# Macaron attention on eight cores: the first four heads score from unsummed, unsplit rotary products of the keys

**Trace summary.** How to read it: one execution, slowest core, us unless ns; L and a number is a source line. 1 busy time by engine, 2 the same in 40 slices (tenths; PEclk the granted TensorE clock), 3 DMA queues, 4 the chain that set the end, 5 groups by cost and what they waited for, 6 DMA issues and landing times.

```text
span 171.2 us, 3088 instructions; the slowest of 8 cores (167.1 to 171.2 us)
## 1 busy us (share of the span) xinstructions
PE 154.9 (90%) x1033; PEld 131.2 (77%) x1033; DVE 116.4 (68%) x349; ACT 65.2 (38%) x144; POOL 77.4 (45%) x94
## 2 busy tenths in 40 slices
PE   7799987799655989999899999999999999998990
PEld 2258775665344979899799999999999999998570
DVE  1664784699938854676977889977667776634532
ACT  3046435433254470425336134256243433335020
POOL 5452856098395190308699706599723000000200
PEclk9999995589975555899999999999999999999999
DMA  3899960014999519972462694471876000000001
GB/s 50 219 233 287 289 237 2 0 44 104 241 236 215 157 19 251 248 173 64 125 131 56 147 200 104 117 176 32 183 154 141 2 4 0 0 4 0 0 0 34
DMA packets 12853, 20.02 MB, mean 117 GB/s; under 512 B 2347, under 2 KB 8598, under 8 KB 12837
## 3 DMA queue, kind: packets, MB, share of 16 engines
q1 hardware_dynamic: 12837, 19.82, 48.3%
HBM read 8.93 MB, written 2.43 MB: 66 GB/s over the span
## 4 chain that ended last, share of the span: by engine, by line
PE 65%; DVE 15%; POOL 7%; DMA 5%; issue 4%; SPq 1%; ACT 1%; DVEq 0%; POOLq 0%
PE PS L1062 22%; PE PS L1025 8%; PE PS L1000 7%; PE PS L1079 6%; DVE rt L739 5%; PE PS L986 5%; PE PS L1041 3%; PE PS L894 3%; DVE early L768 3%; DMA X<-in_x 2%; DMA KS<-parts_k 2%; DVE rt L750 2%; POOL parts_q L461 2%; POOL ws L420 1%; PE PS L1047 1%
## 5 line engine op out<-in xcount | busy, mean ns | idle before, releaser
L1062 PE MATMUL PS<-early,XN 128*128 128x264 f32 (+7 forms) x256 | 47.3, 320 | 0.0
L768 DVE TENSOR_TENSOR early<-PS,early 128x231 f32<-128x231 f32 (+6 forms) x112 | 32.8, 293 | 11.6 <-PE PS L1011 5.8
L1062 PEld LDWEIGHTS PS<-early,XN 128*128 128x128 f32 x256 | 38.7, 196 | 2.0
L457 POOL TENSOR_TENSOR rt<-rt 128x512 f32<-128x512 f32 (+1 forms) x22 | 23.3, 1080 | 18.6 <-DVE rt L739 18.6
L1000 PE MATMUL PS<-QS,KS 128*128 128x264 f32 (+7 forms) x128 | 29.0, 332 | 1.7 <-DMA KS<-parts_k 1.7
L593 ACT ACTIVATE early<-PS 128x496 f32<-128x496 f32 (+1 forms) x48 | 21.0, 503 | 16.4 <-PE PS L1025 16.4
L1000 PEld LDWEIGHTS PS<-QS,KS 128*128 128x128 f32 x128 | 22.5, 218 | 2.4 <-issue 2.1
L739 DVE SCALAR_TENSOR_TENSOR rt<-PS,b_all,rope_k 128x512 f32<-128x512 f32 x32 | 22.2, 743 | 1.9 <-PE PS L986 1.6
L461 POOL TENSOR_TENSOR parts_k<-rt,parts_k 128x512 f32<-128x512 f32 x14 | 18.0, 1305 | 4.9 <-ACT parts_k L570 4.9
L579 ACT ACTIVATE early<-PS 128x264 f32<-128x264 f32 x16 | 6.2, 390 | 36.4 <-PE PS L1011 36.4
L1025 PE MATMUL PS<-QB,KB 67*128 67x264 f32 (+7 forms) x128 | 18.7, 291 | 0.4 <-DVE QB L783 0.4
(11 more groups left out here) (108 smaller groups left out, 211.6 us busy)
## 6 DMA issues: line engine op xcount, KB each, us to landing
KS<-parts_k SPq DMA_DIRECT2D x64, 128.0 KB, 2.9
q_scratch<-parts_q SPq DMA_DIRECT2D x16, 132.0 KB, 2.5
QS<-q_scratch SPq DMA_DIRECT2D x8, 264.0 KB, 4.0
rope_k<-in_rope_k SPq DMA_DIRECT2D x2, 1024.0 KB, 14.4
QB<-q_scratch SPq DMA_DIRECT2D x4, 264.0 KB, 4.8
rt<-in_w SPq DMA_DIRECT2D x4, 256.0 KB, 6.6
rope_q<-in_rope_q SPq DMA_DIRECT2D x1, 528.0 KB, 11.4
X<-in_x SPq DMA_DIRECT2D x2, 256.0 KB, 4.3
```

Source lines behind the costliest of these rows:

```text
L457: pool.tensor_tensor(place[:, 2 * half, :], place[:, 2 * half, :], place[:, 3 - 2 * half, :], ALU.add).then_inc(sums_ready, 1)
L768: dve.tensor_tensor(place, PS[:, bank_of(h, part), start:start + cols_of(b)], place, ALU.max).then_inc(max_steps, 1)
L1062: done = pe.matmul(PS[:, Y_BANK, b * PITCH:NQ], XN[:, b, :], PT[:, h % 2, col:col + cols_of(b)], start=(b == 0), stop=(b == PARTS[2][-1][0]))
```

**Old kernel.**

| what | before |
|---|---|
| median of 3 runs | 173.53 us |
| the profiled execution: own time, span of its slowest core | 173.03 us, 171.2 us |
| PE, DVE, POOL, ACT busy | 154.9, 116.4, 77.4, 65.2 us |
| first products of queries (DVE, L739) begin | 32.05 us |
| key products of the unit (0, 2) (DVE, L739) end | about 39.5 us |
| sums and rests of that unit on DVE (L750, L754) end | about 44.1 us |
| 16 DMAs KS<-parts_k of heads 0 to 3 (SPq, L368) begin, end | 43.4, about 53.5 us |
| second scores of heads 2, 3, 4 begin | 71.87, 78.90, 87.15 us |
| granted TensorE clock, share of full: 44 to 50, 50 to 68, 68 to 74, 74 to 116 us | 0.94, 0.50, 0.85, 1.00 |
| PE busy of each 6 us: 44 to 50, 50 to 56, 56 to 62, 62 to 68, 80 to 86 us | 3.00, 4.17, 5.19, 6.00, 5.25 |

**Task.**

```python
# x: (2, 1024, 128); 16 heads of 64; ffn is a gated square-ReLU layer with a token shift
x = x + 0.5 * ffn(layernorm(x))
x = x + attention(layernorm(x))          # causal
x = x + 0.5 * ffn(layernorm(x))

def attention(x):
    q = (x @ wq.T + bq) as heads;  k = (x @ wk.T + bk) as heads;  v = (x @ wv.T + bv) as heads
    q, k = q * cos + rotate(q) * sin, k * cos + rotate(k) * sin     # rotary, pairs (even, odd)
    scores = q @ k.T / 8, masked above the diagonal
    return softmax(scores) @ v  -> (tokens, 1024) @ wo.T + bo
```

**Change tried.** For the four heads of quad 0, the keys are neither summed nor split. Their four rotary products go by DMA from `rt` straight into KS, 32 partitions each, and the queries, summed by GpSimd but not split, go straight into QS, each half twice (`RAW_QUERIES`). The 128-row contraction then does the sum, and `first_scores` of these heads is a plain fp32 matmul; `second_scores` of these heads uses only the three rows of KB and QB that carry the maximum, over the same columns. ScalarE's copies of the keys, the DVE's sums and rests and the DRAM round of quad 0's queries fall away. The keys of a head go in eight DMAs for heads 0 and 1 (two chunks of 512), in four for heads 2 and 3. The order of the units becomes (0, 1), (0, queries), (0, 2), (1, queries), (1, 1), (1, 2). Quad 1's first key unit is written over the buffer of quad 0's queries, so its products wait until those queries are stacked for all four heads; its second one is written over `rt` and waits for all stacked keys. On VectorE, head 0's maximum stands ahead of these two units, and the second one's products are in the loop's first round. The value products of quads 2 and 3 move ahead, into other banks, and the store and reload of x moves to SyncE's start.

```diff
-FIRST_BANKS = (MAX_BANK, PROJ_BANK, Y_BANK)
-
-
-FIRST_UNITS = [(g, u) for g in range(2) for u in range(UNITS)]
-FIRST_FILLS = 2 * len(FIRST_UNITS)
-QUICK_UNIT = (0, 2)
-
-UNIT_AT = {QUAD * g - 7 + u: (g, u) for g in range(2, QUADS) for u in range(UNITS)}
+
+RAW_HEADS = QUAD
+RAW_QUERIES = (0, 1, 1, 0)
+
+UNIT_ORDER = [(0, 1), (0, UNIT_Q), (0, 2)] + [(g, u) for g in range(1, QUADS) for u in range(UNITS)]
+
+FIRST_BANKS = (MAX_BANK, PROJ_BANK, Y_BANK, MAX_BANK, PROJ_BANK, Y_BANK, MAX_BANK, PROJ_BANK,
+               Y_BANK, PROJ_BANK, Y_BANK, PROJ_BANK)
+FIRST_FILLS = len(FIRST_BANKS)
+FIRST_UNITS = UNIT_ORDER[:5]
+
+
+UNIT_AT = {0: (1, 2)} | {QUAD * g - 7 + u: (g, u) for g in range(2, QUADS) for u in range(UNITS)}
...
+        def unit_place(quad, unit):
+
+            cols = slice(0, unit_cols(unit))
+            if (quad, unit) == (0, UNIT_Q):
+                return parts_k[:, 1, 2:4, :].rearrange("p a (b n) -> p (a b) n", n=CHUNK)[:, :, cols]
+            if (quad, unit) == (1, UNIT_Q):
+                return PT[:, 1, 0:4 * NQ].rearrange("p (a n) -> p a n", n=NQ)
+            if (quad, unit) == (1, 1):
+                return parts_k[:, 1, :, CHUNK:S]
+            return rt[:, 0 if quad == 0 and unit == 1 else 1 if quad == 0 else unit_no(quad, unit) % 2, :, cols]
...
+            def stack_raw_queries(h, part):
+
+                rows, source = slice(HALF * h, HALF * (h + 1)), unit_place(0, UNIT_Q)[:, 2 * part, :]
+                for a in range(4):
+                    if RAW_QUERIES[a] == part:
+                        sp.dma_start(QS[HALF * a:HALF * (a + 1), h, :].bitcast(F32),
+                                     source[rows, :]).then_inc(raw_queries_loaded[h], 16)
+
+            def stack_raw_chunk(h, c, a):
+                rows, cols = slice(HALF * h, HALF * (h + 1)), slice(c * CHUNK, (c + 1) * CHUNK)
+                sp.dma_start(KS[HALF * a:HALF * (a + 1), h, cols].bitcast(F32),
+                             rt[rows, c, a, :]).then_inc(raw_keys_loaded[h][c], 16)
+
+            def stack_raw_keys(h):
+
+                rows = slice(HALF * h, HALF * (h + 1))
+                for a in range(4):
+                    sp.dma_start(KS[HALF * a:HALF * (a + 1), h, :].rearrange("p (c n) -> p c n", c=CHUNKS).bitcast(F32),
+                                 rt[rows, :, a, :]).then_inc(raw_keys_loaded[h][0], 16)
+
+            for half in range(2):
+                sp.wait_ge(products_ready, 4 * unit_no(0, 1) + 2 * half + 2)
+                for h in range(2):
+                    for a in (2 * half, 2 * half + 1):
+                        stack_raw_chunk(h, 0, a)
+            for part in range(2):
+                sp.wait_ge(first_sums_ready, part + 1)
+                for h in range(2):
+                    stack_raw_queries(h, part)
+            for half in range(2):
+                sp.wait_ge(products_ready, 4 * unit_no(0, 2) + 2 * half + 2)
+                for h in range(2):
+                    for a in (2 * half, 2 * half + 1):
+                        stack_raw_chunk(h, 1, a)
+            for h in range(2, RAW_HEADS):
+                for part in range(2):
+                    stack_raw_queries(h, part)
+                stack_raw_keys(h)
...
-                sp.wait_ge(part_rests_ready, 2 * pool_units(g, UNIT_Q))
+                sp.wait_ge(part_rests_ready, 2 * rounded_units(g, UNIT_Q))
...
+            def sum_first_queries():
+
+                place = unit_place(0, UNIT_Q)
+                for half in range(2):
+                    pool.wait_ge(products_ready, 4 * unit_no(0, UNIT_Q) + 4)
+                    pool.tensor_tensor(place[:, 2 * half, :], place[:, 2 * half, :], place[:, 3 - 2 * half, :],
+                                       ALU.add).then_inc(first_sums_ready, 1)
...
+            sum_first_queries()
+            for unit in FIRST_UNITS[3:]:
+                rotate(*unit)
             for h in range(H):
                 if h - 1 in UNIT_AT:
                     rotate(*UNIT_AT[h - 1])
-                if ACT_COPIES <= h + 2 < H:
+                if RAW_HEADS <= h + 2 < H:
...
-            def copy_keys(h):
-
-                act.wait_ge(k_loaded[h % K_RING], 16 * 4 * (h // K_RING + 1))
-                act.activation(KB[0:DK, h % K_RING, :], KS[0:DK, h % K_RING, :], ACT.Copy).then_inc(keys_copied, 1)
...
-            for unit in FIRST_UNITS[:-2]:
-                round_unit(*unit)
-            copy_keys(0)
             begin_max(0)
-            round_unit(*FIRST_UNITS[-2])
-            copy_keys(1)
+            round_unit(1, UNIT_Q)
             begin_max(1)
             for h in range(H):
                 exponentials(h)
                 if h + 2 < H:
                     begin_max(h + 2)
-                if h + 2 < ACT_COPIES:
-                    copy_keys(h + 2)
                 if h == 0:
-                    round_unit(*FIRST_UNITS[-1])
+                    round_unit(1, 1)
...
+                if half == 0:
+                    if (g, u) == (0, 2):
+
+                        dve.wait_ge(weight_rests_ready, QUADS)
+                    elif (g, u) == (1, 1):
+
+                        for h in range(RAW_HEADS):
+                            dve.wait_ge(raw_queries_loaded[h], 16 * 4)
+                    elif (g, u) == (1, 2):
+
+                        for h in range(RAW_HEADS):
+                            for c in range(2 if h < 2 else 1):
+                                dve.wait_ge(raw_keys_loaded[h][c], 16 * 4)
+                    elif n >= unit_no(2, 1):
+                        dve.wait_ge(part_rests_ready, 2 * rounded_units(*UNIT_ORDER[n - 2]))
                 dve.wait_ge(filled, fill + 1)
                 what = half if u == UNIT_Q else 2 + half
                 table = rope_q[:, :, :] if u == UNIT_Q else rope_k[:, :, (u - 1) * CHUNK:u * CHUNK]
                 for k in range(2):
-                    dve.scalar_tensor_tensor(out=rt[:, n % 2, 2 * half + k, cols], in0=PS[:, fill_bank(fill), cols],
+                    dve.scalar_tensor_tensor(out=place[:, 2 * half + k, :], in0=PS[:, fill_bank(fill), cols],
                                              scalar=b_all[:, g, what:what + 1], in1=table[:, 2 * half + k, :],
...
-            def rotate_quickly():
-
-                g, u = QUICK_UNIT
-                n, cols = unit_no(g, u), slice(0, unit_cols(u))
-                place = rt[:, n % 2, :, cols]
-                for half in range(2):
-                    dve.wait_ge(products_ready, 4 * n + 4)
-                    dve.tensor_tensor(place[:, 2 * half, :], place[:, 2 * half, :], place[:, 3 - 2 * half, :],
-                                      ALU.add).then_inc(quick_sums_ready, 1)
-                for half in range(2):
-                    dve.wait_ge(part_heads_ready, 2 * n + half + 1)
-                    dve.tensor_tensor(unit_parts(g, u, 2 + half), place[:, 2 * half, :],
-                                      unit_parts(g, u, half), ALU.subtract).then_inc(quick_rests_ready, 1)
...
             for unit in FIRST_UNITS[:-1]:
                 for half in range(2):
                     products(*unit, half)
-                if unit == QUICK_UNIT:
-                    rotate_quickly()
             dve.wait_ge(mask_loaded, 64)
             for part in range(3):
                 maximum(0, part)
             products(*FIRST_UNITS[-1], 0)
             reduce_max(0)
+            maximum(1, 0)
             shift_rows(0)
-            maximum(1, 0)
             maximum(1, 1)
             products(*FIRST_UNITS[-1], 1)
...
-                if part == 0:
-                    pe.wait_ge(k_loaded[slot], 16 * 4 * (h // K_RING + 1))
-                    pe.wait_ge(q_loaded[h // QUAD % 2], 16 * 3 * (h // Q_RING + 1))
+                keys, queries = KS[:, slot, :], QS[:, h % Q_RING, :]
+                if h < RAW_HEADS:
+
+                    keys, queries = keys.bitcast(F32), queries.bitcast(F32)
+                    if part == 0:
+                        pe.wait_ge(raw_queries_loaded[h], 16 * 4)
+                    if part == 0 or part == 1 and h < 2:
+                        pe.wait_ge(raw_keys_loaded[h][part], 16 * 4)
+                elif part == 0:
+                    pe.wait_ge(k_loaded[slot], key_loads(h))
+                    pe.wait_ge(q_loaded[h // QUAD % 2], 16 * 3 * ((h // QUAD + 1) // 2))
                 if n >= SCORE_BANKS:
 
                     pe.wait_ge(exps_ready, n - SCORE_BANKS + 1)
                 for k, (b, start) in enumerate(PARTS[part]):
-                    pe.matmul(bank[:, start:start + cols_of(b) + extra(b)], KS[:, slot, b * P:(b + 1) * P],
-                              QS[:, h % Q_RING, b * PITCH - extra(b):], start=(k == 0), stop=False,
+                    pe.matmul(bank[:, start:start + cols_of(b) + extra(b)], keys[:, b * P:(b + 1) * P],
+                              queries[:, b * PITCH - extra(b):], start=(k == 0), stop=False,
...
-                if h < ACT_COPIES:
-                    pe.wait_ge(keys_copied, h + 1)
-                else:
```

(127 more changed lines are left out.)

44 lines of the change are left out of this document (16 added, 28 removed).

**Predicted.** TensorE is nearly always busy from about 62 us, so the loop's start and TensorE's work in it set the end; +3.0 + 2.3 - 1.2 - 2.7 = +1.4 gives 174.9 us, range 170.8 to 178.2.

**Outcome.** Change in run time: +4.0%.

The changed kernel is slower: its time is 1.0396 times that of the kernel before (95% interval 1.0319 to 1.0473), which on 173.51 us is 6.9 us more, about 180.4 us. The median of its four runs is 181.94 us; two of these, 183.21 and 199.1 us, are disturbed executions and stand outside the ratio, which rests on the other two, 180.18 and 180.66 us. The profiled execution took 180.66 us.

A forecast was written before the change was run, and what follows sets the result against it.

The forecast's parts named there:

- Step 1: Before the loop: SyncE's 36 DMAs delay quad 1's first key products to 56.4 us, 3.0 us late; head 0's second scores about 59.2.
- Step 2: First scores of quad 0: fp32 costs 1.14 us a head, mostly hidden in waits for heads 0 and 1; heads 2 and 3 add 2.3.
- Step 3: TensorE from 48 us on: denser work should raise the clock earlier, shortening second products and head 1's slow round: -2.7 us.
- Step 4: Round before head 4: quad 1's rotation, freed from quad 0's work, may remove its difference, 8.25 against 7.03 us: -1.2 us.

**Why the prediction was wrong.**

The forecast was 174.9 us, 1.4 us more than before, in a range of 170.8 to 178.2. The measured loss is 6.9 us. Its direction held, and the gate was named rightly; several terms of the sum failed. Below, the gate is the moment at which VectorE can form the products of quad 1's first key unit, a round is the stretch from one head's second scores to the next head's, and the middle core is the median of the eight.

**The main cause is SyncE's queue.** The change lets head 0's scores begin at 41.21 us instead of 49.72, but 40 stacking DMAs go through one queue from 30.95 us to 56.9, one every 0.65 us. On VectorE, the products of quad 1's first key unit wait for the last stacked queries, 4.88 us long, to 55.77; the reduction of head 0's maximum stands behind them, and with it the loop. With only the eight query DMAs of heads 2 and 3 issued by ScalarE, 5.0 of the 6.9 us were gone (ratio to the kernel before 1.0105 instead of 1.0396). With the wait for the queries taken away by another buffer, and the queue left as it is, only 1.8 us went: head 0's second scores came 4.3 us sooner, but the second unit's products then waited 0.5 to 2.5 us for the keys at the end of the same queue, and on the four cores with the longest of these waits the clock fell to half again and head 1's round took 9.7 to 10.9 us instead of 7.4. So it is not one wait but the length of the queue, and what a wait costs is also the clock: in the changed kernel TensorE, with almost nothing to do before the gate, lost the full clock that it had just been granted (on core 4 it was busy for 1.82 us from 52 to 58 us at 0.78, then granted 0.50 to 64 us), while with the eight DMAs on ScalarE the same core was busy for 4.93 us from 52 to 58 us, at 1.00. The Trainium skill, page "DMA: Bandwidth & Descriptors", section "Queues, rings and completion order", says that SyncE and ScalarE each own a row of rings on the same 16 DMA engines. This case agrees: with ScalarE issuing eight DMAs in 5.08 us at nearly the same time, SyncE's eight took 5.11 us, against 5.02 on the same core without them.

**Step 1, the late gate (+3.0 us): mechanism right, size too small.** The gate was forecast at 56.4 us and measured at 55.77, and head 0's second scores at 59.2 and measured at 59.39 on the slowest core. That both are so close is in part luck. The queue began at 30.95 us, not at 32.2; its 36 DMAs took 23.3 us, not 21.3; and the last of them landed about 2 us after it began, not 2.9 us after it ended. From the gate to the second scores it then took 3.6 us instead of 2.8, as a projection of 1.49 us now stands between them on TensorE. And the base was not like for like. The trace's slowest core before was one whose clock was 0.50 (the lower level, 1.2 of 2.4 GHz) from 28 to 34 us, and it had its second scores at 56.27; the middle of the eight cores had them at 53.84, and cores 0, 3 and 6, at the full clock in that stretch, at 52.72, 53.02 and 53.44. After the change seven cores were at the full clock there and have them between 58.4 and 60.3 us; core 3, at 0.70, has them at 62.5. Between cores at the full clock the shift is thus near 5.9 us; in the middle core it went from 53.84 to 59.14: +5.3, not +3.0. Why fewer cores ran at the half clock so early after the change was not settled.

**Step 2, heads 0 and 1 hide the fp32 matmuls in waits: wrong.** Between the second scores of head 0 and of head 1 lie three parts of fp32 first scores (head 1's last, head 2's first two), at the half clock on most cores for most of that time. They stand ahead of, or between, the steps that turn head 1's maximum. That stretch went from 5.92 to 8.65 us, +2.7 that the sum did not have. With fp32r first scores it was 7.22, so about 1.4 us of the 2.7 are the fp32 matmuls. The other 1.3 remained in every run with fp32r, and the sum had nothing for it either: work of quad 1's last key unit, done ahead of the loop before the change, now stands in this stretch. On TensorE it is a projection of 1.63 us, and with fp32r scores TensorE works without a gap from head 0's second scores to the transposes of head 1's maximum. On VectorE it is one more pair of key products ahead of that maximum; VectorE is ready only 0.3 us before the transposes begin, so either alone would have delayed them, and no run takes the two apart. For heads 2 and 3 the forecast had +2.3, 1.14 us a head. That price holds at the full clock, where the three parts of a head take 2.82 us in fp32 and 1.64 in fp32r; at the half clock it is 5.55 against 2.50, 3.05 us a head. Over four heads the first scores were busy 9.2 us longer on the slowest core, 38.2 against 29.0. Head 2's round, which holds one of these parts, is 0.65 longer, and 0.55 of it stays with fp32r; why was not settled.

The Trainium skill, page "FP8 and Floating Point Precision", section "TensorE Precision Notes", gives true fp32 four passes through the array. The trace shows two instructions for each matmul and, as said, 2.82 us against 1.64 for the parts of a head at the full clock and 5.55 against 2.50 at the half clock, so the measured ratios, 1.7 and 2.2, are the ones to reckon with for these small matmuls.

**Step 3, the clock comes back earlier (-2.7 us): it did not.** Read in stretches of half a microsecond, the granted clock is at full for good from 66.4 us in the middle core before the change and from 66.3 us after it. It did rise once before, at about 53 us, but fell again at about 56, while TensorE waited for the gate. Head 1's round did go from 8.97 to 7.41 us in the middle core, -1.6, but because it now begins at 68.1 us, when the clock is back, and not at 59.8: this is part of the late start and no gain beside it. In the slowest core the half clock lasted to 74.5 us and the round took 9.79. The fp32 work does bear on the clock: with fp32r alone it was back only at 73.2 us and the round took 9.16 us, and from 64 to 70 us core 4 was granted 0.50, against 0.86. So the price of the fp32 matmuls and the clock are one term. Taken alone, fp32 against fp32r was worth 0.9 us, less than the intervals, and the middle core reached head 4 at 91.11 us with fp32r and at 90.97 with fp32. Once the queue was shortened, it was worth 2.1 us (1.0105 against 0.9982, with intervals that still overlap; 1.2 us at head 4 of the middle core). This agrees with the Trainium skill, page "TensorE: Matmul & The Clock Gate", section "What's actually happening": "the default state is throttled, and activity releases the throttle".

**Step 4, the round before head 4 loses its waits (-1.2 us): did not come.** It went from 8.00 to 7.83 us. The forecast had taken 8.25 for it, from a start of head 4's second scores at 87.15 us; the trace before has 86.90, which gives 8.00. The trace after shows the same chain in it as before: GpSimd's rests of the next queries, its key copy, its addition of the bias to XQ, and VectorE waiting for that, 1.47 us against 1.46. Freeing quad 1's rotation moved none of these.

The middle core's sum as measured: +5.3 + 2.7 - 1.6 + 0.65 - 0.2 = +6.9 us. Between the slowest cores of the two profiled executions it is +3.12 + 4.09 + 0.10 + 0.64 - 0.16 = +7.79 us: there the first term is as forecast, and the stretch behind head 0 and the clock carry the miss. With the eight DMAs on ScalarE and fp32r first scores together, which makes the scores of four heads less exact, the kernel took 172.35 us against 172.56 before (ratio 0.9982, 0.9929 to 1.0036): the queue and the fp32 matmuls are as large as the whole loss, and without both the change is worth nothing measurable. Its early start is then spent on the way: head 0's second scores begin 1.3 us sooner than before, 52.54 against 53.84, and the longer stretch behind them takes 1.3 back.

**What to carry to other kernels.**

Count the DMAs that one engine issues ahead of each wait: here each cost 0.58 to 0.60 us to issue and 0.65 us of the queue with the gaps, whether it moved 34, 64 or 128 KB, so cutting transfers in two doubles the chain, and here an idle engine with a queue of its own was worth more than a buffer. When a change starts one piece of work earlier, look for the last transfer that anything in the same in-order engine waits for, and for work that the change moves into the stretch behind it. Take the base from the middle of the cores, or from cores with the same clock so far, not from the slowest one alone. Price extra TensorE work together with the clock: the same fp32 scores cost 1.2 us a head more at the full clock and 3.05 at the half clock, and a stretch in which TensorE waits can lose the full clock again.

**What the hardware showed.**

The time to issue hardly depends on size: SyncE's median was 0.575 us for queries of 34 KB, 0.576 for 64 KB and 0.600 for 128 KB. ScalarE issued eight of the first kind in 5.08 us beside SyncE's eight in 5.11. TensorE's clock, just risen, fell again within one wait: on core 4 it was granted 0.78 from 52 to 58 us, where TensorE was busy for 1.82 us, and 0.50 from 58 to 64. More fp32 work on TensorE shortened a later round: head 1's took 7.41 us with fp32 first scores and 9.16 with fp32r ones.
